# Scanned states and the in-place sum of a state-space layer in PSUM, with the gate product split around W_C and W_out on TensorE

### Which function is being tuned?

```
# layer l of 4, x: (sequences, 128, 256); N = 64, DECAY = 0.95, INP = 0.05
x_in, x_gate = split(x @ W_in.T)                  # 512 channels each
u  = silu(causal_conv4(x_in) + cb)
Bu = u @ WB.T                                     # 64 channels
h_t = DECAY * h_(t-1) + INP * Bu_t                # scan over the 128 tokens
y  = (hs @ WC.T + Dv * u) * silu(x_gate)
x  = layernorm(y @ Wo.T + x) * g + b
# then once
h = x + attention(layernorm(x))                   # bucketed attention, 16 heads
h = h + fp8_linear(layernorm(h))
```

### What does the change do?

`hs` is no longer an SBUF tile but the first half of the first W_C bank, which W_C overwrites later. The scaled high copy is made by ScalarE (`states_parts`), beside the second copy of the low rows that it made before; VectorE keeps the low part, moved behind two taps. The sum with D*u is written back into the W_C bank, and the gate product reads it there, so W_C of the next step waits for `y_full` and no longer for `y_taken`. On TensorE the first half of the gate product goes ahead of W_C.

```diff
--- before.py
+++ after.py
@@ -98,7 +98,6 @@
         ul = [ul_all[:, i] for i in range(2)]
         yh = sb("yh", [P, MC, GT], F32R)
         yl = sb("yl", [P, MC, GT], F32R)
-        hs = sb("hs", [P, GT])
         hs_h = sb("hs_h", [P, GT], F32R)
         hs_lh = sb("hs_lh", [P, GT], F32R)
 
@@ -156,6 +155,7 @@
         halves = [b[:].rearrange("p (a t) -> p a t", a=2) for b in banks]
         xin, gin, hc, z, turn = halves[0:2], halves[2:4], halves[4:6], halves[6], halves[7]
         bu = turn[:, 0]
+        hs = hc[0][:, 0]
         wp_banks = banks[6:4:-1]
         rows_bank, back_bank, even_bank, odd_bank = banks[0:4]
         big = [banks[7], banks[4], banks[5], banks[6]]
@@ -518,9 +518,12 @@
                         act.wait_ge(z_done, s)
                     nc.scalar.activation(yh[:, c], u[s % UB][:, c], ACT.Copy).then_inc(y_high, 1)
 
-                def states_twice(s):
+                def states_parts(s):
 
                     act.wait_ge(scanned, s + 1)
+                    if s:
+                        act.wait_ge(hc_done, PAIRS * s)
+                    nc.scalar.activation(hs_h[:], hs, ACT.Copy, scale=INP).then_inc(hs_high, 1)
                     nc.scalar.activation(hs_lh[N:2 * N], hs[0:N], ACT.Copy, scale=INP).then_inc(hs_twice, 1)
 
                 def weights_high(i):
@@ -575,7 +578,7 @@
 
                     taps(0)
                     if alive(i - 1):
-                        states_twice(i - 1)
+                        states_parts(i - 1)
                     taps(1)
                     if i == 0:
                         take_embedded(1)
@@ -768,7 +771,7 @@
 
                 act.wait_ge(scal_loaded, 48)
                 nc.scalar.activation(scal[:, 3:4], scal[:, 0:1], ACT.Exp).then_inc(temp_exp, 1)
-                states_twice(STEPS - 1)
+                states_parts(STEPS - 1)
                 take_norm(0)
                 act.wait_ge(protos_full, 1)
                 nc.scalar.activation(protos_h, protos[:], ACT.Copy).then_inc(protos_high, 1)
@@ -798,31 +801,27 @@
 
                     p = m // 2
                     dve.wait_ge(hc_done, PAIRS * s + p + 1)
-                    nc.vector.scalar_tensor_tensor(u[s % UB][:, m], u[s % UB][:, m], par[:, s // G, 20 + m:21 + m],
+                    nc.vector.scalar_tensor_tensor(hc[p][:, m % 2], u[s % UB][:, m], par[:, s // G, 20 + m:21 + m],
                                                    hc[p][:, m % 2], ALU.mult, ALU.add).then_inc(y_taken, 1)
 
                 def y_gate(s, p):
 
                     c = slice(2 * p, 2 * p + 2)
                     dve.wait_ge(y_taken, MC * s + 2 * p + 2)
-                    nc.vector.tensor_tensor(u[s % UB][:, c], u[s % UB][:, c], gate[s % 2][:, c], ALU.mult
+                    nc.vector.tensor_tensor(u[s % UB][:, c], hc[p], gate[s % 2][:, c], ALU.mult
                                             ).then_inc(y_full, 1)
 
                 def states(s):
 
                     dve.wait_ge(bu_done, s + 1)
-                    if s:
-                        dve.wait_ge(hc_done, PAIRS * s)
-                        dve.wait_ge(hs_twice, s)
-                    nc.vector.tensor_tensor_scan(hs[:], decay[:], bu, 0.0, ALU.mult, ALU.add).then_inc(scanned, 1)
-
-                def states_high(s):
-
-                    dve.wait_ge(scanned, s + 1)
-                    nc.vector.tensor_scalar(hs_h[:], hs[:], INP, None, ALU.mult).then_inc(hs_high, 1)
+                    if s == 0:
+                        dve.wait_ge(x_ready, G)
+                    nc.vector.tensor_tensor_scan(hs, decay[:], bu, 0.0, ALU.mult, ALU.add).then_inc(scanned, 1)
 
                 def states_low(s):
+
                     dve.wait_ge(hs_high, s + 1)
+                    dve.wait_ge(hs_twice, s + 1)
                     nc.vector.scalar_tensor_tensor(hs_lh[0:N], hs[0:N], INP, hs_h[0:N].bitcast(F32), ALU.mult,
                                                    ALU.subtract).then_inc(hs_low, 1)
 
@@ -870,10 +869,10 @@
                         states(i - 1)
                     if alive(i - 3):
                         z_norm(i - 3, 1)
+                    tap(1, 0), tap(1, 1)
                     if alive(i - 1):
-                        states_high(i - 1)
                         states_low(i - 1)
-                    tap(1, 0), tap(1, 1), tap(2, 0), tap(2, 1), tap(3, 0), tap(3, 1)
+                    tap(2, 0), tap(2, 1), tap(3, 0), tap(3, 1)
                     tap(1, 2), tap(1, 3), tap(2, 2), tap(2, 3), tap(3, 2), tap(3, 3)
                     if i == 0:
                         low_part("b", 0)
@@ -1170,7 +1169,6 @@
                 z_norm(STEPS - 3, 0)
                 z_norm(STEPS - 3, 1)
                 states(STEPS - 1)
-                states_high(STEPS - 1)
                 states_low(STEPS - 1)
                 norm_stats(0)
 
@@ -1244,7 +1242,7 @@
                     pe.wait_ge(hs_twice, s + 1)
                     for p in range(PAIRS):
                         if s:
-                            pe.wait_ge(y_taken, MC * (s - 1) + 2 * p + 2)
+                            pe.wait_ge(y_full, PAIRS * (s - 1) + p + 1)
                         else:
                             pe.wait_ge(wp_low, KC)
                         for m in (2 * p, 2 * p + 1):
@@ -1310,6 +1308,13 @@
                             last = in_unit(xin[p], m, m * P)
                         last.then_inc(xin_done, 1)
 
+                    def gate_half(p):
+                        if alive(i - 1):
+                            pe.wait_ge(gated, PAIRS * (i - 1) + p + 1)
+                        for m in (2 * p, 2 * p + 1):
+                            last = in_unit(gin[p], m, INNER + m * P)
+                        last.then_inc(gin_done, 1)
+
                     pe.wait_ge(w_low["x"], i // G + 1)
                     pe.wait_ge(x_high, i + 1)
                     x_half(0)
@@ -1329,19 +1334,15 @@
                                 last = nc.tensor.transpose(turn[:, k, j * T:(j + 1) * T], zn[:, j, k * P:(k + 1) * P],
                                                            ident[:])
                         last.then_inc(z_turned, 1)
+                    if alive(i - 2):
+                        residual(i - 2)
+                    pe.wait_ge(w_low["g"], i // G + 1)
+                    gate_half(0)
                     if alive(i - 1):
-                        if alive(i - 2):
-                            residual(i - 2)
                         states_out(i - 1)
                     if alive(i - 2):
                         layer_out(i - 2)
-                    pe.wait_ge(w_low["g"], i // G + 1)
-                    for p in range(PAIRS):
-                        if alive(i - 1):
-                            pe.wait_ge(gated, PAIRS * (i - 1) + p + 1)
-                        for m in (2 * p, 2 * p + 1):
-                            last = in_unit(gin[p], m, INNER + m * P)
-                        last.then_inc(gin_done, 1)
+                    gate_half(1)
                     if i == 0:
 
                         pe.wait_ge(wk_loaded, 16 * (1 + P // HD))
@@ -1459,7 +1460,7 @@
                                 if c == 0:
                                     pe.wait_ge(scanned, STEPS)
                                 elif c < HC - 1:
-                                    pe.wait_ge(y_taken, MC * STEPS)
+                                    pe.wait_ge(y_full, PAIRS * STEPS)
                                 else:
                                     pe.wait_ge(z_normed, TS * (STEPS - 1))
                             elif i == 1:
```

### Where does the old version spend its time?

The page is one execution under the profiler, slowest core; times in us unless marked ns, Lnnn a source line. Parts: engine busy times, 40 slices in busy tenths (PEclk is TensorE's granted clock), DMA queues, the critical chain, the costliest instruction groups (busy, mean ns, idle before and its releaser), DMA issues.

```text
span 417.5 us, 8437 instructions; the slowest of 8 cores (413.8 to 417.5 us)
## 1 busy us (share of the span) xinstructions
PE 341.8 (82%) x2968; PEld 314.5 (75%) x2968; DVE 370.2 (89%) x771; ACT 271.9 (65%) x674; POOL 272.8 (65%) x233
## 2 busy tenths in 40 slices
PE   0697979978798779787976969899989897997972
PEld 0687879978798779787976958687777786875861
DVE  0489998999999999999999898969898998989774
ACT  2496757747766686567744535488686859669760
POOL 7235975857866787678658559585669558566631
PEclk9999989989999999999988899979999999999896
DMA  6841230011021101100000000000000000000000
GB/s 148 236 90 52 65 100 13 18 50 40 11 65 28 50 0 52 53 25 22 30 2 2 0 0 2 1 2 2 2 2 11 3 15 2 15 0 14 15 9 31
DMA packets 8474, 13.35 MB, mean 32 GB/s; under 512 B 2032, under 2 KB 4208, under 8 KB 8432
## 3 DMA queue, kind: packets, MB, share of 16 engines
q1 hardware_dynamic: 8048, 11.76, 10.7%
q0 software_dynamic: 384, 1.05, 0.9%
HBM read 11.75 MB, written 1.05 MB: 31 GB/s over the span
## 4 chain that ended last, share of the span: by engine, by line
PE 38%; DVE 36%; issue 11%; POOL 6%; ACT 6%; DMA 2%; SPq 0%; DVEq 0%; POOLq 0%
PE bank L1220 19%; PE bank L1281 10%; DVE lmax L934 4%; DVE lsum L950 4%; DVE nmx L961 3%; POOL yl L373 3%; PE bank L1236 2%; PE bank L1252 2%; DVE u_all L942 2%; DVE gate_all L942 2%; DVE u_all L862 2%; DMA win_raw<-in_win 2%; DVE nt L921 2%; PE bank L1254 2%; DVE hs_lh L826 2%
## 5 line engine op out<-in xcount | busy, mean ns | idle before, releaser
L367 POOL TENSOR_TENSOR ul_all<-u_all,uh_all 128x512 fp32r<-128x512 f32 x32 | 47.9, 1498 | 45.0 <-ACT u_all L574 45.0
L862 DVE SCALAR_TENSOR_TENSOR u_all<-bank,par,u_all 128x254 f32<-128x254 f32 (+2 forms) x192 | 75.7, 462 | 0.1
L573 ACT ACTIVATE uh_all<-u_all 128x512 fp32r<-128x512 f32 x32 | 20.2, 632 | 53.4 <-DVE u_all L862 53.3
L1220 PE MATMUL bank<-xh,win_h 128*128 128x256 f32 x256 | 52.9, 289 | 1.4 <-ACT xh L511 1.4
L1220 PE MATMUL bank<-xl,win_h 128*128 128x256 f32 x256 | 52.5, 287 | 0.0
L1220 PE MATMUL bank<-xh,win_l 128*128 128x256 f32 x256 | 52.5, 287 | 0.0
L667 ACT ACTIVATE x_res<-bank,nmx 128x128 f32<-128x128 f32 x128 | 45.4, 391 | 5.6 <-DVE nmx L961 5.4
L373 POOL TENSOR_TENSOR yl<-u_all,yh 128x512 fp32r<-128x512 f32 x32 | 45.2, 1425 | 3.1 <-ACT yh L519 3.0
L1220 PEld LDWEIGHTS bank<-xh,win_h 128*128 128x128 f32 x256 | 40.9, 196 | 1.9 <-issue 1.8
L1252 PE MATMUL bank<-hs_h,wc_h 128*128 128x256 f32 x64 | 18.2, 314 | 29.1 <-issue 24.0
L431 POOL TENSOR_TENSOR x_res<-x_res,srec 128x512 f32<-128x512 f32 x31 | 32.4, 1057 | 14.1 <-DVE srec L966 14.1
(11 more groups left out here) (161 smaller groups left out, 1105.7 us busy)
## 6 DMA issues: line engine op xcount, KB each, us to landing
win_raw<-in_win SPq DMA_DIRECT2D x8, 512.0 KB, 7.8
wo_raw<-in_wo SPq DMA_DIRECT2D x4, 512.0 KB, 4.0
wc_raw<-in_wc SPq DMA_DIRECT2D x8, 128.0 KB
out<-zn SPq DMA_DIRECT2D x8, 128.0 KB, 1.7
wb_raw<-in_wb SPq DMA_DIRECT2D x4, 128.0 KB
protos<-in_protos SPq DMA_DIRECT2D x32, 0.2 KB
win_raw<-in_wq SPq DMA_DIRECT2D x1, 512.0 KB, 5.0
win_raw<-in_wkv SPq DMA_DIRECT2D x1, 512.0 KB
```

What stands on the lines that cost most here:

```text
L367: nc.gpsimd.tensor_tensor(ul[s % 2][:, c], u[s % UB][:, c], uh[s % 2][:, c].bitcast(F32), ALU.subtract).then_inc(u_low, 1)
L573: nc.scalar.activation(uh[i % 2][:, c], u[i % UB][:, c], ACT.Silu)
L862: nc.vector.scalar_tensor_tensor(dst[:, :, n:T], src[:, :, 0:T - n], par[:, k_par, 4 * m + 3 - n:4 * m + 4 - n], dst[:, :, n:T], ALU.mult, ...
L1220: last = nc.tensor.matmul(outp, l(k), r(k), start=(n == 0), stop=(n == 3 * chunks - 1))
```

### How fast was the old version?

| | |
|---|---|
| time, median of 3 runs | 418.91 us (418.74 to 420.71) |
| span of the profiled execution, slowest core | 417.5 us (cores 413.8 to 417.5) |
| mean granted TensorE clock, that core | 0.959 |
| VectorE busy | 370.2 us (89%) |
| TensorE busy, matmuls | 341.8 us (82%) |
| GpSimd busy | 272.8 us (65%) |
| ScalarE busy | 271.9 us (65%) |

### What did the forecast say?

The prediction took VectorE to set the pace at 14.02 us a step. A new step of about 12.3 us, 1.7 us less over some 13 steps, saves 22 us, giving 397 us, range 390 to 407.

### What happened to the run time?

Change in run time: -9.0%.

The changed kernel takes 382.24 us, median of 4 runs (382.07 to 382.68), against 419.11 us for the kernel before in the same comparison (4 runs). The ratio is 0.910, 95% interval 0.906 to 0.913: 36.9 us or 9% faster. The span of the profiled execution falls from 417.5 to 380.9 us.

The account below looks back on a forecast made before the run.

Parts of the forecast that it names:

- step of 12.3 us: Steady layer step after the change, from scan to scan: about 12.3 us, 1.7 us less than before.
- VectorE paces the steps, and two of its operations are waits: Steady steps of 14.02 us: scaled copy (1.03 us) and low part (2.45 us) wait for GpSimd; low part falls to 0.5.
- VectorE leaves the lead, TensorE takes it: Steady steps: VectorE falls by 1.0 + 1.9 us to about 11.1 us, leaving TensorE's 11.65 us as the floor.
- TensorE's floor: TensorE's own work in a steady step, without its 2.37 us idle ahead of W_C: about 11.65 us.
- The loop over taps, SiLU, low part of u, W_B and scan: Dependency loop through each layer step, put at about 11.1 us, so some waits come back.
- A ceiling of 24 us: TensorE ahead of W_C: at most its idle time, 24.0 us over ten steps and a little, can be won.
- Number of steps: Layer steps that gain: some 13, each 1.7 us shorter, 22 us in all.
- Half of the gate product as cover for the states: TensorE ahead of W_C: 12 matmuls, some 1.4 us, of cover while the states travel through ScalarE.
- Sums and gate products on PSUM cost about what they did: VectorE's sums and gate products reading or writing PSUM: about the same cost as before.
- The way to a loss: PSUM in place dearer, ScalarE copy delaying taps and SiLU: loop stays 14 us or more, about 422 us; chance slower 0.04.

### Why the direction was right and the gain too small

The main cause: the scanned states moved from SBUF to PSUM, and VectorE's operations on them no longer wait for GpSimd. With that part alone in the kernel before, the time fell from 418.8 to 385.7 us, 33.1 of the 36.9 us of the whole change. With only that part taken back from the changed kernel it rose from 382.2 to 399.1 us, 16.9 us. The two figures differ because the parts overlap: with the states in SBUF ScalarE's copy and the new order take away some of the same waits. The prediction had the mechanism and sized the gain at 22 us; the term that failed is the new step of 12.3 us.

- **VectorE paces the steps, and two of its operations are waits (held).** Before, the low part of the states took a median of 2.45 us and the scaled copy 1.02 us; with the states in PSUM they take 0.42 and 0.41 us on VectorE, beside the same GpSimd work. The low part was forecast at 0.5 us. Its time in the kernel before follows the GpSimd operation beside it and not its own size: 2.45 us beside one of 2.40 us, 1.50 us beside one of 1.27 us, and 0.42 us where GpSimd stood still, with the same operands in SBUF. The short GpSimd operation as a group (busy us, mean ns, idle before), one low part beside it, which starts 0.04 us after it, and one with GpSimd at rest:

```profile
L402 POOL TENSOR_TENSOR wc_hl<-wc_raw,wc_h 64x512 fp32r<-64x512 f32 x3 | 3.8, 1267 | 0.4
...
126.11 1.50 DVE L826 SCALAR_TENSOR_TENSOR hs_lh<-hs,hs_h 64x256 fp32r<-64x256 f32 x1
...
239.35 0.42 DVE L826 SCALAR_TENSOR_TENSOR hs_lh<-hs,hs_h 64x256 fp32r<-64x256 f32 x1
```

By the Trainium skill, page "SBUF — State Buffer", section "Who interferes with whom", a VectorE instruction with two SBUF inputs contends with a GpSimd instruction that reads SBUF, and one with at most one SBUF input outside the two-port modes does not. The trace agrees: 2.45 us against 0.41 us.

- **VectorE leaves the lead, TensorE takes it (held).** VectorE's busy time fell from 189.8 to 147.8 us over 14 steps, and TensorE's idle time in them from 28.5 to 1.4 us. With 8 matmuls of each step left out, 0.96 us, the changed kernel took 375.0 instead of 382.2 us: TensorE's work is what its steps cost.

- **A step of 12.3 us (failed: the mis-sized term).** The prediction took 11.65 us as TensorE's floor, the old step of 14.02 us less its pause of 2.37 us, and added 0.65 us for waits through ScalarE and GpSimd. Measured was 11.43 us, with none of these waits on TensorE. The 0.65 us rested on a count of near 11 us a step for each of the two engines. In the step that was read ScalarE was busy for 9.36 us and GpSimd for 11.14 us, and of the latter 0.64 us was GpSimd's own wait for VectorE's gate product. In the steady steps of the changed kernel they carried 9.4 to 9.7 and 8.4 to 10.1 us of 11.43, and what they made was ready in time. The loop over taps, SiLU, low part of u, W_B and scan, put at 11.1 us, did not hold the step either: without the product of y's high part with the low part of W_out, which is not in that loop, a step took 10.79 us. The floor was high because 14.02 - 2.37 us still held what the pause itself costs TensorE. In a full stream a matmul of 0.28 us is followed by the next after 0.12 us; ahead of a pause the other 0.16 us are covered by nothing, and the first W_C matmul behind it took 0.36 us and had its successor after 0.20 instead of 0.12 us: 0.24 us a step. In the changed kernel the step is the sum of its matmuls at about 0.12 us each. Over 14 steps the 0.65 us make 9 us and the floor 3 us of the missed gain.

- **A ceiling of 24 us "and a little" (failed).** The prediction summed the idle time ahead of W_C in ten steps. The 14 steps between the second and the last scan lost 27.1 us of idle time, and another 8.9 us because TensorE's own work got shorter. Before, four steps took 15.5 to 15.8 us. Three of them had a mean granted clock of 0.89, and the same matmuls took about 1.5 us more; the last had 0.78 and took 12.38 us for 80 matmuls, against 9.81 us for 81 at 1.00 after. The timeline of one has the pause of 2.37 us, then matmuls 0.12 us apart, and from 0.9 us after the pause on 0.21 us apart for 3.4 us: the clock had gone from its 2.4 GHz level to the lower one.

```profile
57.81 0.36 PE L1252 MATMUL bank<-hs_h,wc_h 128*128 128x256 f32 x1 [2.37 <-issue]
58.00 0.28 PE L1254 MATMUL bank<-hs_lh,wc_hl 128*128 128x256 f32 x1
...
58.89 0.41 PE L1281 MATMUL bank<-wo_h,yh 128*128 128x256 f32 x1
59.10 0.41 PE L1281 MATMUL bank<-wo_l,yh 128*128 128x256 f32 x1
```

By an estimate from the busy times, some 3 of the 8.9 us are the 0.23 us that each pause costs the stream (14 steps), and some 6 us are the clock. The step of 14.02 us from which the forecast was drawn was an undisturbed one and showed nothing of this. It was near the mean of 14.04 us all the same, since steps of 12.1 to 13.5 us made up for the slow ones. So the clock broke the ceiling, and not the forecast of the old step. Other steps had the same pause and no drop, so a pause does not bring one every time, and the one low stretch of the changed kernel's steps, in the first of them, came behind a pause too, 1.5 us ahead of W_B. Without pauses ahead of W_C the other thirteen ran at 1.00, but with the states back in SBUF and pauses of 0.8 us and more the mean over the 14 steps was 1.00 too. How pause and drop are tied was not tried.

- **Number of steps (undersized).** 1.7 us over 13 steps is 22 us; 14.04 - 11.46 us, the means over 14 steps, is 2.57 us each and 36.0 us in all. The size of the gain per step, not their number, carries nearly all of the error.

- **Half of the gate product as cover for the states (held in sign, small).** Taken back alone, it cost 5.8 us: ScalarE makes two copies one after the other, VectorE's low part waits for both, and without the cover TensorE paused a little ahead of W_C in every step, of 11.82 us. But with the states in PSUM the need for the cover came with the copy on ScalarE. With the copy left on VectorE and the old order, and states and sum in PSUM, the kernel took 383.3 us against 382.2, a difference within the intervals; by the traces the 14 steps were 1.4 us longer.

- **Sums and gate products on PSUM cost about what they did (true of the operations, incomplete for the kernel).** A sum took 0.467 us before and 0.477 after, a product 0.75 and 0.68. What was missed is that the product, with both operands in SBUF, meets GpSimd in either direction. In the kernel before GpSimd's operation beside it grew from 1.30 to 1.94 us; with the sum alone put back into SBUF in the changed kernel the product itself grew to 1.01 us on average, and the kernel took 389.7 us, 7.5 us more, of which the steps of the profiled execution show 4.9 us. In the kernel before with the states in PSUM the same move changed the 14 steps by 0.3 us only, as TensorE held them at 11.54 us either way. Why its price differs so between the two was not tried.

- **The way to a loss (did not occur).** Neither PSUM in place nor ScalarE's extra 0.38 us a step slowed a loop in the changed kernel; ScalarE had 1.7 to 2 us a step to spare.

### What carries over to other kernels?

On an engine that looks full, compare the mean duration of an operation with its smallest, or with an equal-sized one of other operands; if the long ones end just behind an operation of GpSimd, the time is a wait, and one operand in PSUM can take it away, here 90% of a gain of 37 us. When the pacing engine is relieved, size the new step by the next engine's instructions in an undisturbed stream and not by the old step less its pause, and count the slow restart that each pause costs it besides (0.23 us a step here). Look also for stretches at a lower granted clock, some 6 us here, which may go with the pauses. Measure the parts of a joint change apart before carrying them on, both added alone and taken back alone: here, with the states in PSUM, the reordering mended only what moving the copy had brought.

### What did the runs show of the hardware?

- An operation of two values per partition can wait too. The variance plus epsilon (128x2, SBUF to SBUF, one tensor input) took 170 ns in the changed kernel and a median of 598 ns before, when it ran beside a GpSimd operation stretched by the gate product.
- The scaled copy from SBUF took 0.285 us at its fastest, from PSUM 0.414 us, yet PSUM was the better place, since the median from SBUF was 1.02 us. By the Trainium skill, page "VectorE: DVE Perf Modes", section "Why PSUM operands drop a tier", the faster fp32 mode needs both SBUF read ports and a PSUM operand ends it; the minima agree with that.
- The gate product with both operands in SBUF gave way when the GpSimd operation had started 0.34 us before it (1.50 us against 0.69). When the recorded starts were 0.12 us apart it was GpSimd's operation that grew, by 0.64 us, although its start is recorded first. These rows of the kernel before show it:

```profile
161.59 1.94 POOL L367 TENSOR_TENSOR ul_all<-u_all,uh_all 128x512 fp32r<-128x512 f32 x1 [1.02 <-ACT u_all L574]
...
161.71 0.67 DVE L808 TENSOR_TENSOR u_all<-u_all,gate_all 128x512 f32<-128x512 f32 x1
```
